# Attention by pairs of heads: row maxima and second pass of two heads at a time, maxima split on GpSimd, a shorter lead

## The chip, the cores and the metric

One Trainium2 chip, 8 cores. Every core runs the same program on its own batch of 512 tokens with 128 features; only the key maximum of the first layer looks at all batches. The metric is the device time of the slowest core in microseconds (us), the median of several executions.

## The reference, cut to what matters

The model is four residual layers: a Performer encoder, an attention and mixture-of-experts layer, a rotary causal attention, and the attention and mixture-of-experts layer again. The change touches the softmax attention of the last three (blocks L0, L1, L2 in the trace; L1 is the causal one):

```
# 16 heads of 8 features, 512 tokens
scores = einsum('bqhd,bkhd->bhqk', q, k) / sqrt(8)
# L1 only: q, k rotated (RoPE), scores of later keys set to -1e9
attn = softmax(scores, axis=-1)
out  = einsum('bhqk,bkhd->bqhd', attn, v)
```

## The kernel before, in words

`attention_front` makes q and k, splits each into three bf16 parts and stacks them, so that one bf16 matmul over 72 rows gives scores of fp32 quality. Rows 72 to 74 of the q stack hold the negated row maximum, again in three bf16 parts; the k stack has ones there. `attention_main` (line 1178) then works on 4 groups of 4 heads (`GH`), in two passes:

- **First pass** (`first_pass`, L1328): scores of 128 queries by up to 512 keys into one of three PSUM banks, `BANKS = (0, 1, 7)`; VectorE takes the row maximum from there (`maximum`, L1252). A group has 16 such units, ordered by query tile and then head. The causal block computes only the keys up to its query tile (128 to 512 of them) and adds a mask with a second small matmul (L1331).
- **The maxima.** After 16 units TensorE transposes the 128x16 maxima (`turn_max`, L1343), VectorE negates and splits them into three parts in four dependent steps (`split_max`, L1261 to L1267), and SyncE writes the parts with three DMAs into the stack (L1244).
- **Second pass** (`second_pass`, L1357): transposed scores, now with the maximum subtracted inside the matmul, of 128 keys for two heads into two of four PSUM banks; ScalarE turns both into exponentials in one instruction (`exponential`, L1295, up to 128x1024). A group has 8 such units, ordered by key tile (`kt = u // 2`) and then pair of heads.
- **Values** (`values`, L1373): for one key tile and all four heads, fp32 products with v, each head on its own 32 columns of the array, summed over the key tiles in bank 6. `copy_out` (ScalarE, L1303), `turn_out` (TensorE, L1382) and `context` (VectorE, L1275 and L1278) finish a group.

All of it is a software pipeline written out by hand. A slot n holds one second-pass unit and, `LEAD` slots ahead, two first-pass units; there are 32 slots with a second pass, and `LEAD` is 13 (15 in the causal block). So the first `LEAD` slots have a first pass alone, and the last `LEAD` a second pass alone. The list `uses` fixes the order in which the three banks are used (scores, turned maxima, turned outputs); each use may start when the third use before it has been read (`bank_free`). `values` come in slots 3, 5, 7 and 9 of a group, counted from its first second-pass slot; `copy_out` in slot 9 and `turn_out` in slot 11. Every engine executes in program order, so a wait holds back all that stands behind it on that engine.

On SyncE the stacks of groups 1 to 3 are loaded from DRAM first (L1233, six DMAs of 288 KB), then the maxima are sent group by group. GpSimd has nothing to do in this part. At the start of the lead `project_values` (L1389) makes v, in PSUM bank 4.

Of the kernel before, what the change touches and what calls it, by code (L numbers as in the profile page):

```python
# [8 lines left out]
BF16 = mybir.dt.bfloat16  # L9
# [5 lines left out]
P = 128  # L15
# [925 lines left out]
def attention_memory(nc, c, st, name):  # L941
# [7 lines left out]
    a["pt"] = st.sb(name + "_probs_t", [P, 4, 2, SEQ])  # L949
    a["ot"] = st.sb(name + "_out_t", [P, SEQ])  # L950
    a["mx"] = st.sb(name + "_row_max", [P, 2, GH * QT])
    a["mp"] = st.sb(name + "_max_parts", [GH * QT, 2, PARTS, P], BF16)
    a["mr"] = st.sb(name + "_max_rest", [GH * QT, P])
# [224 lines left out]
def attention_main(nc, block, st, name, causal, c, w, a, ps, ctx_all):  # L1178
# [3 lines left out]
    qs, ks, vs, pt, ot, mx, mp, mr, rec = (a[n] for n in ("qs", "ks", "vs", "pt", "ot", "mx", "mp", "mr", "rec"))  # L1182
    UNITS = 2 * QT
    MAXES = GH * QT
    OUT_BANK = 6
    LEAD = 15 if causal else 13
# [6 lines left out]
    for n in range(-LEAD, SLOTS + UNITS):  # L1193
        ahead = n + LEAD
        if ahead < SLOTS:
            uses += [("scores", ahead // UNITS, 2 * (ahead % UNITS) + half) for half in range(2)]
        if ahead % UNITS == 0 and 0 < ahead <= SLOTS:
            uses.append(("max", ahead // UNITS - 1))
        if n % UNITS == 3 and n > UNITS:
            uses.append(("out", n // UNITS - 1))  # L1200
# [7 lines left out]
    m_loaded = [st.sem(f"{name}max_loaded{g}") for g in range(GROUPS)]  # L1208
    m_step = st.sem(name + "max_split_step")
    m_split = st.sem(name + "max_split")  # L1210
# [9 lines left out]
    def first_query(kt):  # L1220
        return kt * P if causal else 0

# [7 lines left out]
    def _(sp):  # L1230
# [7 lines left out]
        for g in range(1, GROUPS):  # L1238
            load(g)
        for g in range(GROUPS):  # L1240

            sp.wait_ge(m_split, g + 1)
            for i in range(PARTS):
                sp.dma_start(qs[ROWS + i:ROWS + i + 1, g, :, :].rearrange("p h (i q) -> p (h i) q", i=QT),  # L1244
                             mp[:, g % 2, i, :]).then_inc(m_loaded[g], 16)

    @block.vector
    def _(dve):
        def maximum(g, u):
            i, h = u // GH, u % GH  # L1250
            dve.wait_ge(use_ready, order("scores", g, u) + 1)
            nc.vector.reduce_max(mx[:, g % 2, h * QT + i:h * QT + i + 1], ps[:, bank("scores", g, u), 0:keys(i)],  # L1252
                                 AX.X).then_inc(use_done, 1)

        def split_max(s):

            if s >= 2:
                dve.wait_ge(m_loaded[s - 2], 16 * PARTS)
            dve.wait_ge(use_ready, order("max", s) + 1)
            m = ps[0:MAXES, bank("max", s), 0:P]  # L1260
            nc.vector.tensor_scalar(mp[:, s % 2, 0, :], m, -1.0, None, ALU.mult).then_inc(m_step, 1)  # L1261
            dve.wait_ge(m_step, s * 2 + 1)
# [493 lines left out]
```

## Time and profile before

| | us |
|---|---|
| median of 3 executions (554.97 to 569.3) | 555.56 |
| profiled execution, its own time | 555.45 |
| its span, slowest core (the others from 546.7) | 553.6 |
| first maximum to last copy of the outputs, L0 | 188.27 to 249.76 |
| the same, L1 (causal) | 340.28 to 394.90 |
| TensorE busy / VectorE / ScalarE / GpSimd | 476.4 / 297.0 / 203.5 / 38.6 |

The three attention blocks are about a third of the span. Rows of a timeline give the start, the busy time and the number of instructions merged into a row; times count from the start of the span. Single matmuls show a latency that overlaps the next one, so the distance between starts tells what one costs TensorE.

### The profile page before, as it was taken

The page shows a single profiled execution, that of the slowest core. Times are in us where ns is not written, and L with a number is a line of the kernel's source. Part 1 is how long each engine was busy: PE and PEld are TensorE (multiplying, and loading weights), DVE is VectorE, ACT ScalarE, POOL GpSimd, SP SyncE. Part 2 cuts the span into 40 slices and gives each one's busy share as a digit, 9 for nine tenths or more (in the row PEclk, how much of TensorE's full clock was granted, in tenths as well). Part 3 has the DMA queues.
Part 4 walks back from the last instruction along what each step waited for, and adds up shares of the span by engine and source line. Part 5 has one row for each costly group of instructions (what it writes and reads, how often), then busy time and mean ns, then how long its engine had stood idle before and what let it go on. Part 6 is the DMA issues. An engine that isn't in the chain of part 4 may idle for free. (4 is left out here: it accounts for less than half of the span.)

```text
span 553.6 us, 6918 instructions; the slowest of 8 cores (546.7 to 553.6 us)
## 1 busy us (share of the span) xinstructions
PE 476.4 (86%) x2616; PEld 261.6 (47%) x2632; DVE 297.0 (54%) x723; ACT 203.5 (37%) x281; POOL 38.6 (7%) x66
## 2 busy tenths in 40 slices
PE   5999899997964789997999966899668999889996
PEld 4555466553743213315677743454322232447775
DVE  3697765846346799802311145885159993232111
ACT  1335343110020417683433303165440568443331
POOL 2100000620134000000000010000010000000000
PEclk8899999998986869998999997699986899989999
DMA  6877000000000540000000005500036000000000
GB/s 166 190 197 200 9 0 1 3 0 0 1 0 1 187 114 2 2 1 1 0 2 2 0 4 178 123 3 3 1 129 167 9 3 2 0 1 0 1 1 19
DMA packets 27870, 23.84 MB, mean 43 GB/s; under 512 B 4726, under 2 KB 25022, under 8 KB 27838
## 3 DMA queue, kind: packets, MB, share of 16 engines
q1 hardware_dynamic: 27838, 23.40, 15.9%
q8 instruction: 21, 0.34, 0.3%
q14 instruction: 11, 0.09, 0.1%
HBM read 15.81 MB, written 7.34 MB: 42 GB/s over the span
## 5 line engine op out<-in xcount | busy, mean ns | idle before, releaser
L1252 DVE TENSOR_REDUCE L_row_max<-ps 128x1 f32<-128x512 f32 (+3 forms) x192 | 106.4, 614 | 12.8 <-PE ps L1331 8.5
L1295 ACT ACTIVATE L_probs_t<-ps 128x1024 f32<-128x1024 f32 (+3 forms) x96 | 83.8, 918 | 70.3 <-PE ps L1357 47.1
L1328 PE MATMUL ps<-k_stack,q_stack 128*128 128x512 bf16 (+3 forms) x181 | 69.2, 417 | 11.8 <-DVE L_row_max L1252 5.0
L761 PE MATMUL ps<-a_wkp,m_yt 128*128 128x512 f32 x112 | 52.8, 599 | 0.0
L1357 PE MATMUL ps<-q_stack,k_stack 128*128 128x512 bf16 (+3 forms) x187 | 50.5, 357 | 2.1 <-ACT L_probs_t L1295 1.1
L1328 PEld LDWEIGHTS ps<-k_stack,q_stack 128*128 128x128 bf16 x192 | 19.6, 102 | 65.0 <-DVE L_row_max L1252 42.8
L508 DVE TENSOR_REDUCE m_tile_max<-ps 128x1 f32<-128x1024 f32 x32 | 39.0, 1220 | 20.8 <-PE ps L761 20.7
L1373 PE MATMUL ps<-L_probs_t,v_stack 128*32 128x512 f32 (+3 forms) x384 | 46.0, 551 | 1.0 <-ACT L_probs_t L1295 0.7
L73 PE MATMUL ps<-ones,identb 128*128 128x256 bf16 x192 | 26.6, 305 | 14.5 <-PEq L61 11.4
L1558 PE MATMUL ps<-L2e_xt,ffn_w 128*128 128x512 f32 x64 | 30.8, 626 | 0.9 <-ACT L2e_xt L1593 0.9
L1607 ACT ACTIVATE L2e_ht<-ps,ffn_b 128x512 f32<-128x512 f32 x32 | 21.6, 686 | 26.2 <-PE ps L1558 25.6
L1567 PEld LDWEIGHTS ps<-ffn_w,L0e_ht 128*128 128x128 f32 x256 | 29.7, 192 | 3.3 <-issue 3.3
L1567 PEld LDWEIGHTS ps<-ffn_w,L2e_ht 128*128 128x128 f32 x256 | 29.7, 192 | 3.3 <-issue 3.3
L1607 ACT ACTIVATE L0e_ht<-ps,ffn_b 128x512 f32<-128x512 f32 x32 | 21.6, 686 | 24.5 <-PE ps L1558 23.8
L73 PEld LDWEIGHTS ps<-ones,identb 128*128 128x128 bf16 x192 | 20.7, 109 | 19.5 <-issue 15.0
L1558 PE MATMUL ps<-L0e_xt,ffn_w 128*128 128x512 f32 x64 | 29.1, 597 | 0.9 <-ACT L0e_xt L1593 0.9
L761 PEld LDWEIGHTS ps<-a_wkp,m_yt 128*128 128x128 f32 x112 | 20.0, 190 | 20.8 <-issue 20.5
L1567 PE MATMUL ps<-ffn_w,L0e_ht 128*128 128x128 f32 x256 | 29.7, 275 | 0.0
L1567 PE MATMUL ps<-ffn_w,L2e_ht 128*128 128x128 f32 x256 | 29.7, 275 | 0.0
L1357 PEld LDWEIGHTS ps<-q_stack,k_stack 128*128 128x128 bf16 x192 | 15.6, 98 | 27.7 <-ACT L_probs_t L1295 16.2
L1687 DVE SCALAR_TENSOR_TENSOR L0e_acc<-ps,L0e_gate,L0e_acc 128x128 f32<-128x128 f32 x28 | 7.9, 344 | 34.1 <-PE ps L1567 34.0
L1687 DVE SCALAR_TENSOR_TENSOR L2e_acc<-ps,L2e_gate,L2e_acc 128x128 f32<-128x128 f32 x28 | 7.9, 345 | 34.1 <-PE ps L1567 34.0
(327 smaller groups left out, 573.7 us busy)
## 6 DMA issues: line engine op xcount, KB each, us to landing
L_q_parts<-L_front_parts SPq DMA_DIRECT2D x9, 384.0 KB, 3.9
L_k_parts<-L_front_parts SPq DMA_DIRECT2D x9, 384.0 KB, 4.0
q_stack<-L_q_parts SPq DMA_DIRECT2D x9, 288.0 KB
k_stack<-L_k_parts SPq DMA_DIRECT2D x9, 288.0 KB
x_every<-in_L_attn_a_x SPq DMA_DIRECT2D x8, 256.0 KB, 7.4
ffn_w<-in_L_ffn_W SPq DMA_DIRECT2D x1, 2048.0 KB
q_stack<-L_max_parts SPq DMA_DIRECT2D x36, 4.0 KB, 1.7
a_wk<-in_L_attn_a_Wk SPq DMA_DIRECT2D x1, 512.0 KB, 5.2
```

What stands on the lines that cost most here:

```text
L73: nc.tensor.matmul(ps[:, bank, 0:2 * P], c["identb"][:], c["ones"][:].bitcast(BF16), start=True, stop=True)
L508: v.tensor_reduce(tmax[:, n:n + 1], flat2(features(n)), AX.X, ALU.max).then_inc(max_done, 1)
L761: last = nc.tensor.matmul(banks[:, half, :], cols, weights[:, half * 512:(half + 1) * 512], start=True, stop=True)
L1252: nc.vector.reduce_max(mx[:, g % 2, h * QT + i:h * QT + i + 1], ps[:, bank("scores", g, u), 0:keys(i)], AX.X).then_inc(use_done, 1)
L1295: nc.scalar.activation(pt[:, u % 4, :, q0:SEQ], ps[:, 2 + 2 * (u % 2):4 + 2 * (u % 2), q0:SEQ], ACT.Exp, scale=scale).then_inc(exp_done, 1)
L1328: last = nc.tensor.matmul(ps[:, to, 0:keys(i)], qs[:, g, h, i * P:(i + 1) * P], ks[:, g, h, 0:keys(i)], start=True, stop=not causal)
L1357: last = nc.tensor.matmul(ps[:, pair, q0:SEQ], ks[:, t, h, kt * P:(kt + 1) * P], qs[:, t, h, q0:SEQ], start=True, stop=not causal)
L1373: last = nc.tensor.matmul(ps[32 * h:32 * h + 32, OUT_BANK, q0:SEQ], vs[:, t, kt, h, :], pt[:, 2 * (kt % 2) + h // 2, h % 2, q0:SEQ], start ...
L1558: nc.tensor.matmul(ps[:, UP_BANKS[f], :], w["w1"][:, e, f * P:(f + 1) * P], xt[:, par, :], start=True, stop=True).then_inc(up_ps, 1)
L1567: last = nc.tensor.matmul(ps[:, 4 + e % 2, i * P:(i + 1) * P], ht[:, e % 2, f, i * P:(i + 1) * P], w["w2"][:, e * FC + f, :], start=f == 0 ...
L1607: nc.scalar.activation(ht[:, e % 2, f, :], ps[:, UP_BANKS[f], :], ACT.Gelu_apprx_tanh, bias=w["b1"][:, e * FC + f:e * FC + f + 1]).then_in ...
L1687: last = v.scalar_tensor_tensor(dst, ps[:, 4 + e % 2, i * P:(i + 1) * P], gate[:, par, i, e:e + 1], acc[:, par, i, :], ALU.mult, ALU.add)
```

## The change

A group is now worked as two pairs of heads. First-pass units come in the order pair, query tile, head (`unit`), so that a pair's 8 maxima are complete after 8 units. GpSimd, not VectorE, splits them, before they are turned, in four dependent steps on 128x8; TensorE then turns the three parts together by a bf16 matmul with the identity (128x24 to 24x128), VectorE only negates the result, and one DMA writes it into the stack. The turn stands between the two first-pass units of a slot, three units after the pair's last one. The second pass runs through the four key tiles of one pair and then of the other. Values still take four heads at once, so the exponentials of the first pair are kept longer: eight buffers instead of four, five for the first pair and three for the second (`pt_slot`). Values move to slots 6, 8, 10 and 12 of a group, in the last group to 5, 6, 7 and 8; `copy_out` to slot 12 and `turn_out` to slot 13. `LEAD` becomes 9, and 11 in the causal block. The stack loads of groups 2 and 3 are issued behind the first and second DMA of maxima. `project_values` waits for all four copies of q to have left PSUM.

```
@@ 949
-    a["pt"] = st.sb(name + "_probs_t", [P, 4, 2, SEQ])
+    a["pt"] = st.sb(name + "_probs_t", [P, 8, 2, SEQ])
@@ 951,3
-    a["mx"] = st.sb(name + "_row_max", [P, 2, GH * QT])
-    a["mp"] = st.sb(name + "_max_parts", [GH * QT, 2, PARTS, P], BF16)
-    a["mr"] = st.sb(name + "_max_rest", [GH * QT, P])
+    a["mx"] = st.sb(name + "_row_max", [P, 2, 2 * QT])
+    a["mp"] = st.sb(name + "_max_parts", [P, 2, PARTS, 2 * QT], BF16)
+    a["mt"] = st.sb(name + "_max_parts_t", [PARTS * 2 * QT, 2, P], BF16)
+    a["mr"] = st.sb(name + "_max_rest", [P, 2 * QT])
@@ 1182
-    qs, ks, vs, pt, ot, mx, mp, mr, rec = (a[n] for n in ("qs", "ks", "vs", "pt", "ot", "mx", "mp", "mr", "rec"))
+    qs, ks, vs, pt, ot, mx, mp, mt, mr, rec = (a[n] for n in ("qs", "ks", "vs", "pt", "ot", "mx", "mp", "mt", "mr", "rec"))
@@ 1184
-    MAXES = GH * QT
+    MAXES = 2 * QT
+    PAIRS = 2 * GROUPS
@@ 1186
-    LEAD = 15 if causal else 13
+    LEAD = 11 if causal else 9
@@ 1196,4
-            uses += [("scores", ahead // UNITS, 2 * (ahead % UNITS) + half) for half in range(2)]
-        if ahead % UNITS == 0 and 0 < ahead <= SLOTS:
-            uses.append(("max", ahead // UNITS - 1))
-        if n % UNITS == 3 and n > UNITS:
+            uses.append(("scores", ahead // UNITS, 2 * (ahead % UNITS)))
+        if ahead % QT == 1 and QT < ahead <= SLOTS + 1:
+            uses.append(("max", ahead // QT - 1))
+        if ahead < SLOTS:
+            uses.append(("scores", ahead // UNITS, 2 * (ahead % UNITS) + 1))
+        if n % UNITS == 5 and n > UNITS:
@@ 1208
-    m_loaded = [st.sem(f"{name}max_loaded{g}") for g in range(GROUPS)]
+    m_loaded = [st.sem(f"{name}max_loaded{s}") for s in range(PAIRS)]
@@ 1210
-    m_split = st.sem(name + "max_split")
+    m_parts = st.sem(name + "max_parts_ready")
@@ 1222,0
+    def unit(u):
+        return (u % MAXES) // 2, 2 * (u // MAXES) + u % 2
+    def pt_slot(t, u):
+        j = t * QT + u % QT
+        return j % 5 if u < QT else 5 + j % 3
+    def values_slot(t, kt):
+        return t * UNITS + 6 + 2 * kt if t < GROUPS - 1 else t * UNITS + 5 + kt
+    def earlier_values(t, u):
+        users = [(t_, u_) for t_ in range(t + 1) for u_ in range(UNITS)
+                 if pt_slot(t_, u_) == pt_slot(t, u) and (t_, u_) < (t, u)]
+        return users[-1][0] * QT + users[-1][1] % QT + 1 if users else 0
@@ 1238,8
-        for g in range(1, GROUPS):
-            load(g)
-        for g in range(GROUPS):
-            sp.wait_ge(m_split, g + 1)
-            for i in range(PARTS):
-                sp.dma_start(qs[ROWS + i:ROWS + i + 1, g, :, :].rearrange("p h (i q) -> p (h i) q", i=QT),
-                             mp[:, g % 2, i, :]).then_inc(m_loaded[g], 16)
+        load(1)
+        for s in range(PAIRS):
+            sp.wait_ge(use_done, order("max", s) + 1)
+            g, h = s // 2, 2 * (s % 2)
+            sp.dma_start(qs[ROWS:ROWS + PARTS, g, h:h + 2, :].rearrange("p h (i q) -> p (h i) q", i=QT),
+                         mt[:, s % 2, :]).then_inc(m_loaded[s], 16)
+            if s < 2:
+                load(s + 2)
+    @block.gpsimd
+    def _(pool):
+        g = nc.gpsimd
+        for s in range(PAIRS):
+            pool.wait_ge(use_done, order("scores", s // 2, MAXES * (s % 2) + MAXES - 1) + 1)
+            if s >= 2:
+                pool.wait_ge(use_ready, order("max", s - 2) + 1)
+            parts = mp[:, s % 2, :, :]
+            g.tensor_copy(parts[:, 0, :], mx[:, s % 2, :]).then_inc(m_step, 1)
+            pool.wait_ge(m_step, s * 3 + 1)
+            g.tensor_tensor(mr[:], mx[:, s % 2, :], parts[:, 0, :], ALU.subtract).then_inc(m_step, 1)
+            pool.wait_ge(m_step, s * 3 + 2)
+            g.tensor_copy(parts[:, 1, :], mr[:]).then_inc(m_step, 1)
+            pool.wait_ge(m_step, s * 3 + 3)
+            g.tensor_tensor(parts[:, 2, :], mr[:], parts[:, 1, :], ALU.subtract).then_inc(m_parts, 1)
@@ 1250
-            i, h = u // GH, u % GH
+            (i, h), s = unit(u), 2 * g + u // MAXES
@@ 1252
-            nc.vector.reduce_max(mx[:, g % 2, h * QT + i:h * QT + i + 1], ps[:, bank("scores", g, u), 0:keys(i)],
+            if s >= 2 and u % MAXES == 0:
+                dve.wait_ge(m_parts, s - 1)
+            nc.vector.reduce_max(mx[:, s % 2, (h % 2) * QT + i:(h % 2) * QT + i + 1], ps[:, bank("scores", g, u), 0:keys(i)],
@@ 1255
-        def split_max(s):
+        def negate_turned(s):
@@ 1258
-                dve.wait_ge(m_loaded[s - 2], 16 * PARTS)
+                dve.wait_ge(m_loaded[s - 2], 16)
@@ 1260,8
-            m = ps[0:MAXES, bank("max", s), 0:P]
-            nc.vector.tensor_scalar(mp[:, s % 2, 0, :], m, -1.0, None, ALU.mult).then_inc(m_step, 1)
-            dve.wait_ge(m_step, s * 2 + 1)
-            nc.vector.scalar_tensor_tensor(mr[:], m, -1.0, mp[:, s % 2, 0, :], ALU.mult, ALU.subtract).then_inc(use_done, 1)
-            dve.wait_ge(use_done, order("max", s) + 1)
-            nc.vector.tensor_copy(mp[:, s % 2, 1, :], mr[:]).then_inc(m_step, 1)
-            dve.wait_ge(m_step, s * 2 + 2)
-            nc.vector.tensor_tensor(mp[:, s % 2, 2, :], mr[:], mp[:, s % 2, 1, :], ALU.subtract).then_inc(m_split, 1)
+            nc.vector.tensor_scalar(mt[:, s % 2, :], ps[0:PARTS * MAXES, bank("max", s), 0:P], -1.0, None,
+                                    ALU.mult).then_inc(use_done, 1)
@@ 1284
-                split_max(use[1])
+                negate_turned(use[1])
@@ 1291
-            kt, q0 = u // 2, first_query(u // 2)
+            q0 = first_query(u % QT)
@@ 1294,2
-            at(act, pv_done, t * QT + (kt - 1))
-            nc.scalar.activation(pt[:, u % 4, :, q0:SEQ], ps[:, 2 + 2 * (u % 2):4 + 2 * (u % 2), q0:SEQ],
+            at(act, pv_done, earlier_values(t, u))
+            nc.scalar.activation(pt[:, pt_slot(t, u), :, q0:SEQ], ps[:, 2 + 2 * (u % 2):4 + 2 * (u % 2), q0:SEQ],
@@ 1314
-            if u == 1 and t > 0:
+            if u == 4 and t > 0:
@@ 1320
-            i, h, to = u // GH, u % GH, bank("scores", g, u)
+            (i, h), to = unit(u), bank("scores", g, u)
@@ 1324
-            if g == 0 and u < GH:
+            if g == 0 and i == 0:
@@ 1341
-            pe.wait_ge(use_done, order("scores", s, MAXES - 1) + 1)
+            pe.wait_ge(m_parts, s + 1)
@@ 1343
-            nc.tensor.transpose(ps[0:MAXES, bank("max", s), 0:P], mx[:, s % 2, :], c["ident"][:]).then_inc(use_ready, 1)
+            nc.tensor.matmul(ps[0:PARTS * MAXES, bank("max", s), 0:P], mp[:, s % 2, :, :].rearrange("p j m -> p (j m)"),
+                             c["identb"][:], start=True, stop=True).then_inc(use_ready, 1)
@@ 1346,2
-            kt, q0 = u // 2, first_query(u // 2)
-            if u == 0:
+            kt, q0 = u % QT, first_query(u % QT)
+            if kt == 0:
@@ 1349
-                pe.wait_ge(m_loaded[t], 16 * PARTS)
+                pe.wait_ge(m_loaded[2 * t + u // QT], 16)
@@ 1355
-                h = 2 * (u % 2) + n
+                h = 2 * (u // QT) + n
@@ 1368
-            pe.wait_ge(exp_done, t * UNITS + (2 * kt + 2))
+            pe.wait_ge(exp_done, t * UNITS + (QT + kt + 1))
@@ 1374
-                                        pt[:, 2 * (kt % 2) + h // 2, h % 2, q0:SEQ],
+                                        pt[:, pt_slot(t, QT * (h // 2) + kt), h % 2, q0:SEQ],
@@ 1386,0
+            pe.wait_ge(a["act_kept"], GH)
@@ 1403,0
+            if ahead % QT == 1 and QT < ahead <= SLOTS + 1:
+                turn_max(ahead // QT - 1)
@@ 1406,5
-            if ahead % UNITS == 0 and 0 < ahead <= SLOTS:
-                turn_max(ahead // UNITS - 1)
-            if t > 0 and u == 1:
-                values(t - 1, QT - 1)
-            if t > 0 and u == 3:
+            if t > 0 and u == 5:
@@ 1412,2
-            if now and u % 2 == 1 and u > 1:
-                values(t, u // 2 - 1)
+            for t_ in range(GROUPS):
+                for kt in range(QT):
+                    if values_slot(t_, kt) == n:
+                        values(t_, kt)
```

## Rows read from the trace of the kernel before

**Rows 1.** The page, part 1 and one group of part 5: busy; mean ns; idle before.

```profile
PE 476.4 (86%) x2616; PEld 261.6 (47%) x2632; DVE 297.0 (54%) x723; ACT 203.5 (37%) x281; POOL 38.6 (7%) x66
...
L1252 DVE TENSOR_REDUCE L_row_max<-ps 128x1 f32<-128x512 f32 (+3 forms) x192 | 106.4, 614 | 12.8 <-PE ps L1331 8.5
```

**Rows 2.** Timeline of ScalarE: start us, busy us, instruction, count, idle before.

```profile
205.13 3.07 ACT L1295 ACTIVATE L_probs_t<-ps 128x1024 f32<-128x1024 f32 x3 [13.96 <-PE ps L1357]
...
244.09 3.90 ACT L1295 ACTIVATE L_probs_t<-ps 128x1024 f32<-128x1024 f32 x4 [0.43 <-PE ps L1357]
249.18 0.58 ACT L1303 COPY L_out_t<-ps 128x512 f32<-128x512 f32 x1 [1.19 <-PE ps L1373]
...
359.53 2.13 ACT L1295 ACTIVATE L_probs_t<-ps 128x1024 f32<-128x1024 f32 x2 [10.73 <-PE ps L1362]
...
394.32 0.58 ACT L1303 COPY L_out_t<-ps 128x512 f32<-128x512 f32 x1 [0.55 <-PE ps L1373]
...
432.92 3.10 ACT L1295 ACTIVATE L_probs_t<-ps 128x1024 f32<-128x1024 f32 x3 [14.37 <-PE ps L1357]
...
476.95 0.58 ACT L1303 COPY L_out_t<-ps 128x512 f32<-128x512 f32 x1 [1.19 <-PE ps L1373]
```

**Rows 3.** Timeline of VectorE, lead stretch of the first block.

```profile
188.27 10.95 DVE L1252 TENSOR_REDUCE L_row_max<-ps 128x1 f32<-128x512 f32 x18
199.13 0.27 DVE L1261 TENSOR_SCALAR L_max_parts<-ps 16x128 bf16<-16x128 f32 x1
...
200.00 0.28 DVE L1267 TENSOR_TENSOR L_max_parts<-L_max_rest,L_max_parts 16x128 bf16<-16x128 f32 x1
200.20 9.64 DVE L1252 TENSOR_REDUCE L_row_max<-ps 128x1 f32<-128x512 f32 x16
...
216.15 2.53 DVE L1252 TENSOR_REDUCE L_row_max<-ps 128x1 f32<-128x512 f32 x4 [0.29 <-PE ps L1328]
```

**Rows 4.** Timeline of TensorE with both passes, same block.

```profile
214.72 1.07 PE L1373 MATMUL ps<-L_probs_t,v_stack 128*32 128x512 f32 x8
...
215.95 0.59 PE L1357 MATMUL ps<-q_stack,k_stack 128*128 128x512 bf16 x2
...
216.38 0.59 PE L1328 MATMUL ps<-k_stack,q_stack 128*128 128x512 bf16 x2
...
217.55 1.06 PE L1373 MATMUL ps<-L_probs_t,v_stack 128*32 128x512 f32 x8
...
221.06 0.63 PE L1382 MATMUL ps<-ident,L_out_t 128*128 128x128 f32 x4 [0.33 <-DVE L_row_max L1252]
```

**Rows 5.** Timeline of the causal block, TensorE's reduced widths and one VectorE run.

```profile
354.50 6.73 DVE L1252 TENSOR_REDUCE L_row_max<-ps 128x1 f32<-128x128 f32 x16
...
369.48 0.22 PE L1328 MATMUL ps<-k_stack,q_stack 128*128 128x128 bf16 x1
...
369.59 0.59 PE L1357 MATMUL ps<-q_stack,k_stack 128*128 128x512 bf16 x2
...
378.58 0.39 PE L1328 MATMUL ps<-k_stack,q_stack 128*128 128x512 bf16 x1
...
378.86 0.59 PE L1357 MATMUL ps<-q_stack,k_stack 128*128 128x512 bf16 x2
```

**Rows 6.** Windows of the lead: length, busy (count) per engine, granted clock, DMA share.

```profile
200.00:204.00 4.00, 3.45 (x7) 0.60 (x7) 4.00 (x8) 0.00 (x0) 0.00 (x0) 0.50 0.41 88
204.00:208.00 4.00, 3.61 (x14) 1.20 (x15) 4.00 (x8) 2.77 (x3) 0.00 (x0) 0.92 0.00 0
```

**Rows 7.** Timeline of GpSimd: small copies, and dependent additions of 128x512.

```profile
111.00 0.22 POOL L465 COPY stack_rows_of_part<-identb 32x24 bf16<-32x24 bf16 x1
...
151.71 1.26 POOL L475 TENSOR_TENSOR x_every<-x_every,a_ln_g 128x512 f32<-128x512 f32 x1 [1.23 <-DVE x_every L138]
153.06 1.27 POOL L477 TENSOR_TENSOR x_every<-x_every,a_ln_b 128x512 f32<-128x512 f32 x1
```

**Rows 8.** The page, part 6: the maxima's DMAs, KB, us to landing.

```profile
q_stack<-L_max_parts SPq DMA_DIRECT2D x36, 4.0 KB, 1.7
```

## The prediction, made before the changed kernel ran

> **What bounds the kernel now.** The page comes first [rows 1]: TensorE is busy 86% of the span, VectorE 54%. Neither number decides, because the three attention blocks change their limit as they go; so I read the engines' timelines stage by stage. In the lead of block L0, VectorE runs without a gap: 18 maxima in 10.95 us, then 16 in 9.64, which is 0.60 each, and a split takes 199.13 to 200.20, 1.07 us [rows 3]. The lead is bound by VectorE; 26 units and one split stand before the first exponential at 205.13 [rows 2]. Once values have begun, TensorE is the limit: two matmuls of 512 columns start 0.43 apart, so one costs 0.213, and one call of values starts 2.83 after the last [rows 4]. Two slots hold eight such matmuls, 1.71, so a call of values costs 1.12 with its fill. VectorE idles 0.29 in each such period [rows 3]. After the last first-pass unit ScalarE (four exponentials in 3.90, 0.975 each [rows 2]) and TensorE (0.43 + half of 1.12 = 0.99 a slot) are nearly equal. L2 repeats L0: first exponential to last copy is 44.05 us in both [rows 2].
>
> **The lead, non-causal.** 18 units instead of 26 stand before the first exponential, and one negation instead of a split. The negation is the first step of the old split on 24 rows instead of 16; I take its 0.27 [rows 3]. Gain 8 x 0.60 + 1.07 - 0.27 = 5.6: first exponential at 199.5.
>
> **GpSimd's chain.** No row has a 128x8 subtraction there. Below: nothing but 0.1 for each step, 0.75 with four hand-overs. Nearest: a small copy takes 0.22, and dependent additions start 1.35 apart with 1.26 busy, so a hand-over is 0.09 [rows 7]. Four steps of 0.2, four hand-overs: 1.1 us, my value; above, twice what VectorE needed (199.13 to 200.28 [rows 3]), 2.3. Is it covered? From the pair's last maximum VectorE still has three maxima, 1.8 us, and the turn needs 1.1 plus some 0.35 to be written: covered in the lead by 0.35. With values running, TensorE has 2.6 us of work between the pair's last unit and the turn (1.12 + 7 x 0.213), against about 0.95 for the last maximum and 1.1: covered too.
>
> The Trainium skill (GPSIMD Engine Reference, Engine selection) advises against elementwise work there, as about twice as slow as VectorE for two inputs. That rule would make the chain 2.3 us; the copy of 0.22 against VectorE's 0.21 to 0.28 does not show it at this size, where the fixed part rules.
>
> **Both passes, non-causal.** Values start in slot 6, so slots 0 to 5 are bound by VectorE: 12 x 0.60 + 0.27 = 7.5, and 0.5 for two slots that begin at the half clock: the clock was 0.50 in 200 to 204 and came back only as the second pass joined [rows 6]. Exponential 6 at 207.5. Slots 6 to 22: 17 x 0.853 + nine calls of values x 1.12 = 24.6; four turns of maxima at 0.15 (two 128-column matmuls start 0.11 apart with the next [rows 5], plus the fill) 0.6; two output turns at 0.63 [rows 4] 1.3. Exponential 23 at 234.0. Five tail slots at 1.0: exponential 28 at 239.0, against 244.09 [rows 2].
>
> **The end, non-causal.** Here part of the gain is given back. Slots 28 to 32 each carry values, and the output turn of slot 13 of a group stands before the last group's first. It waits for a copy that stands behind exponential 28 on ScalarE: 239.0 + 0.98 + 0.58 = 240.6; turn to 241.25; then TensorE alone is the limit: values 1.12, second pass 0.43, values 1.12, second pass 0.43, two values 2.24: 246.6, against a last copy at 249.18 [rows 2]. **Gain 2.6 us in each of L0 and L2.**
>
> **The causal block.** Its units are short: 16 maxima in 6.73, 0.42 each [rows 5]. Lead gain: 8 x 0.42 + 1.07 - 2 x 0.27 = 3.9. But the three maxima behind a pair's last now are two of 128 keys and one of 256, 0.95 us in place of 1.8, so the turn comes 0.65 late, twice in the lead: -1.3. The unit ahead of the first second pass is 512 wide at the half clock: -0.5. Lead gain 2.1, from 359.53 [rows 2] to 357.4. Later: eight more first-pass units beside the second pass, each 0.11 to 0.28 on TensorE by width [rows 5], mean 0.195: 1.6. Slots 0 to 5 bound by VectorE and the late turn: 1.0. TensorE reaches the turn 1.1 us after the pair's last unit when no values stand between, 1.6 with the narrow ones, 2.0 with wider ones, and needs 2.0: stalls of 0.9, 0.4 and 0.1 in slots 6, 14 and 22, 1.4 in sum. Half clock 0.5. Cheaper turns -0.2. The end has the same wait for the copy, paid by slack that the old tail had. Sum 4.3 lost, 2.1 gained: **2.2 us slower in L1.** Here TensorE, which was nearly full, gets work that the lead used to hold.
>
> **At nothing.** Buffers: an exponential reuses one whose values stand at least a slot earlier in TensorE's order, so it waits for nothing new. DMAs: 24 instead of 36, landing 1.7 after issue [rows 8]; a pair's maxima are turned four slots (over 5 us) before use. The first is issued at about 195.3, behind only the loads of group 1, and needed at 198.7. The loads of groups 2 and 3 move behind the first and second of them, to about 195.6 and 200.9 in L0, and are wanted in slots 7 and 15, over 10 us later. On GpSimd the bias addition of L1's end now stands behind the chains; the last of them ends some 10 us before its reader. The wait in `project_values` is over when TensorE gets there (the q copies precede the first maximum). VectorE's saved 2 us after the lead lie where it idles.
>
> **Sum.** 2 x -2.6 + 2.2 = -3.0 on a profiled execution of 555.45, which stands at the median of 555.56: **552.6 us**.
>
> **The rivals.**
> *A, the causal stalls don't show* (chain near 0.75, clock up at once): L1 at 0, the others at -3.2 each: 549. For it: small GpSimd steps; against: the 1.1 us of work before the turn is short of any such chain.
> *B, slower: the chain takes VectorE's place as the bound.* At 2.1 us, one more than assumed, the turn holds TensorE at `m_parts` with both passes behind it. Non-causal: three turns late by 0.64 and four by 0.45, 3.7 a block; causal 7.9: 15.3 in all, 568. It decides from a chain of 1.5 us, where the sum is zero. For it: GpSimd ran no chain of small steps before, and 2.4 ns a column in the wide addition [rows 7]; against: the 0.22 copy.
> *C, the half clock lasts through the six slots without values.* Four matmuls at 0.427 are 1.71 a slot against 1.20: 2.5 more in L0 and L2, 3.4 in L1: 561. For it: 0.50 at the lead's end; against: it rose as the second pass joined [rows 6].
> The Trainium skill (TensorE: Matmul & The Clock Gate, Part 1) says that activity releases the throttle, and these slots are active; by that C is unlikely.
> *D, the maxima arrive late*, behind a load on the same engines: the second pass starts as late as 1 to 2 us behind, the gain halves: 554.5. Against: the margin of 1.7.
> *E, the earlier start is not real*: the lead is as long as before for a wait that I missed: the price of the ends remains, 558.
>
> **How the numbers follow.** Forecast 0.44 (550.5 to 555.5), A 0.18, B 0.13, C 0.10, D 0.08, E 0.07. The range 546.5 to 561 leaves out B's greater part and a fast end of A. Two per cent is 11.1 us, about what a measurement of this kernel can tell from no change: faster than 544.4 needs everything at once, 0.05; over 566.7 is B's upper half and stray stalls, 0.07; the rest 0.88.
>
> **What would show it.** The first exponential of L0 11.2 us after the first maximum, not 16.9; a GpSimd chain of 1.1; no idle of VectorE before the negation in L0 but 0.6 in L1's lead; TensorE waiting for GpSimd in L1's slots 6 and 14; a wait for L1303 of some 0.9 before the last group's values; blocks L0 and L2 shorter by 2.6, L1 longer by 2.2. A chain over 1.5 us, or L1 equal or shorter, would make it wrong.

## The result, and the profile after

The changed kernel takes **549.12 us** (median of 7 executions, 548.27 to 567.45) against 555.56 before. The ratio is 0.988 (95% interval 0.9855 to 0.9903), so it is 6.7 us faster, 5.4 to 8.1. Forecast were 3.0. The time lies in the range and the direction is right, but the forecast gain is less than half of what came. (In some executions part of the eight cores runs several per cent longer at a lower granted clock; ratios leave such executions out, means given for fewer than eight cores leave such cores out, and a run without a ratio had too few other executions.)

The page of the changed kernel, its first part and the group that answers to the maxima of [rows 1]:

```profile
PE 474.0 (87%) x2644; PEld 263.7 (48%) x2644; DVE 290.2 (53%) x699; ACT 205.2 (38%) x281; POOL 57.3 (10%) x162
...
L1294 DVE TENSOR_REDUCE L_row_max<-ps 128x1 f32<-128x512 f32 (+2 forms) x192 | 108.3, 614 | 18.0 <-PE ps L1367 10.4
```

TensorE and ScalarE are busy within 2.5 us of before, VectorE 7 less and GpSimd 19 more (the splits have moved). The 192 maxima cost what they cost before, 614 ns each in the mean. The gain is in the order of the work, so it has to be looked for stage by stage. Timeline of ScalarE on the slowest core, number 5, whose span is 546.5 us (start, busy, instruction, count, idle before). It answers to [rows 2]:

```profile
199.85 1.02 ACT L1331 ACTIVATE L_probs_t<-ps 128x1024 f32<-128x1024 f32 x1 [8.44 <-PE ps L1394]
...
236.08 3.90 ACT L1331 ACTIVATE L_probs_t<-ps 128x1024 f32<-128x1024 f32 x4 [0.39 <-PE ps L1394]
...
246.49 0.59 ACT L1339 COPY L_out_t<-ps 128x512 f32<-128x512 f32 x1 [1.19 <-PE ps L1410]
...
353.36 1.02 ACT L1331 ACTIVATE L_probs_t<-ps 128x1024 f32<-128x1024 f32 x1 [8.43 <-PE ps L1399]
...
392.17 0.59 ACT L1339 COPY L_out_t<-ps 128x512 f32<-128x512 f32 x1 [0.55 <-PE ps L1410]
...
424.84 1.02 ACT L1331 ACTIVATE L_probs_t<-ps 128x1024 f32<-128x1024 f32 x1 [8.60 <-PE ps L1394]
...
471.49 0.59 ACT L1339 COPY L_out_t<-ps 128x512 f32<-128x512 f32 x1 [1.19 <-PE ps L1410]
```

Predicted for L0 were 199.5 for the first exponential and 246.6 for the last copy. Both are met within 0.4 us, but partly by luck: this core's first maximum stands at 187.66, 0.61 earlier than the 188.27 from which the forecast counted. From the first maximum the exponential came after 12.2 us (forecast 11.2) and the copy after 58.8 (58.3). The larger error is in where the old kernel stood. Measured the same way on all eight cores, from a block's first maximum to its first exponential (lead) and from there to the start of its last copy (mean over cores, us):

| | L0 | L1 | L2 |
|---|---|---|---|
| before | 17.62 + 44.43 = 62.05 | 19.24 + 34.77 = 54.01 | 18.22 + 44.03 = 62.25 |
| after | 11.84 + 46.79 = 58.63 | 17.41 + 38.87 = 56.28 | 11.97 + 46.73 = 58.70 |
| difference | -3.4 | +2.3 | -3.55 |
| predicted | -2.6 | +2.2 | -2.6 |

The three blocks give 4.7 us. The other stretches between the first block's front and the end differ by -0.65 together. They hold no changed instruction but the wait in `project_values`, and the order of one GpSimd addition at the end of L1. The stretch before L0, all of it unchanged code, differs by -1.5. That sums to 6.9, the difference of the mean spans (550.15 and 543.3). On the two slowest cores alone, 0 before and 5 after, the blocks give only 3.2 us (176.9 and 173.7 in sum), close to the forecast 3.0. That match would be luck: which core is slowest changes from one execution to the next, so the means are used from here on.

Lead of L0, core 5, VectorE and then GpSimd. It answers to [rows 3]:

```profile
187.66 2.47 DVE L1294 TENSOR_REDUCE L_row_max<-ps 128x1 f32<-128x512 f32 x4
190.84 4.28 DVE L1294 TENSOR_REDUCE L_row_max<-ps 128x1 f32<-128x512 f32 x7 [0.71 <-PE ps L1364]
195.04 0.27 DVE L1302 TENSOR_SCALAR L_max_parts_t<-ps 24x128 bf16<-24x128 f32 x1
195.24 1.26 DVE L1294 TENSOR_REDUCE L_row_max<-ps 128x1 f32<-128x512 f32 x2
```

```profile
193.39 0.19 POOL L1278 CAST L_max_parts<-L_row_max 128x8 bf16<-128x8 f32 x1 [16.75 <-DVE L_row_max L1294]
193.66 0.20 POOL L1280 TENSOR_TENSOR L_max_rest<-L_row_max,L_max_parts 128x8 f32<-128x8 f32 x1
193.93 0.19 POOL L1282 CAST L_max_parts<-L_max_rest 128x8 bf16<-128x8 f32 x1
194.20 0.20 POOL L1284 TENSOR_TENSOR L_max_parts<-L_max_rest,L_max_parts 128x8 bf16<-128x8 f32 x1
```

The chain takes 1.01 us from its first start to its last end (1.1 predicted), the negation 0.27 as predicted, and VectorE does not idle before it: the chain is covered here. TensorE does wait for the chain at the turn, 0.68 us there, but it is not the limit in this stretch. VectorE's one idle time, 0.71, is one that the sum did not have.

In the causal block the same negation does wait. Timeline of VectorE (the second turn, which is the last of the lead, and the third) and of TensorE (the second turn), core 5:

```profile
351.58 0.28 DVE L1302 TENSOR_SCALAR L_max_parts_t<-ps 24x128 bf16<-24x128 f32 x1 [0.36 <-PE ps L1379]
...
355.86 0.28 DVE L1302 TENSOR_SCALAR L_max_parts_t<-ps 24x128 bf16<-24x128 f32 x1 [0.60 <-PE ps L1379]
```

```profile
351.31 0.23 PE L1379 MATMUL ps<-identb,L_max_parts 128*24 128x128 bf16 x1 [0.56 <-POOL L_max_parts L1284]
```

The end of L0 on TensorE. It waits for the copy of group 2 ahead of that group's turn, 0.23 us on each of the eight cores where some 0.9 was forecast, and then runs full, as predicted:

```profile
240.52 0.66 PE L1419 MATMUL ps<-ident,L_out_t 128*128 128x128 f32 x4 [0.23 <-ACT L_out_t L1339]
241.10 1.07 PE L1410 MATMUL ps<-L_probs_t,v_stack 128*32 128x512 f32 x8
...
244.17 2.25 PE L1410 MATMUL ps<-L_probs_t,v_stack 128*32 128x512 f32 x16
```

### The profile page after: what moved, and what is told of

It reads as the page before. It is cut to its first block and busy times, and to the rows that moved or that the text cites. A ratio compares the mean times of both kernels' runs of the same rounds, so it can differ in the third digit from the quotient of the medians.

```text
span 546.5 us, 7078 instructions; the slowest of 8 cores (540.8 to 546.5 us)
## 1 busy us (share of the span) xinstructions
PE 474.0 (87%) x2644; PEld 263.7 (48%) x2644; DVE 290.2 (53%) x699; ACT 205.2 (38%) x281; POOL 57.3 (10%) x162
## 5 line engine op out<-in xcount | busy, mean ns | idle before, releaser
L1294 DVE TENSOR_REDUCE L_row_max<-ps 128x1 f32<-128x512 f32 (+2 forms) x192 | 108.3, 614 | 18.0 <-PE ps L1367 10.4
L1331 ACT ACTIVATE L_probs_t<-ps 128x1024 f32<-128x1024 f32 (+1 forms) x96 | 85.3, 918 | 63.3 <-PE ps L1394 39.0
L1364 PE MATMUL ps<-k_stack,q_stack 128*128 128x512 bf16 (+2 forms) x192 | 67.8, 388 | 9.3 <-DVE L_row_max L1294 5.2
L1394 PE MATMUL ps<-q_stack,k_stack 128*128 128x512 bf16 (+1 forms) x192 | 52.4, 359 | 0.5 <-ACT L_probs_t L1331 0.5
L73 PE MATMUL ps<-ones,identb 128*128 128x256 bf16 x192 | 28.4, 318 | 14.6 <-PEq L61 11.4
L1596 PE MATMUL ps<-L0e_xt,ffn_w 128*128 128x512 f32 x64 | 29.1, 597 | 0.9 <-ACT L0e_xt L1631 0.9
L1596 PE MATMUL ps<-L2e_xt,ffn_w 128*128 128x512 f32 x64 | 29.1, 597 | 0.9 <-ACT L2e_xt L1631 0.9
```

The source lines that it names most:

```text
L73: nc.tensor.matmul(ps[:, bank, 0:2 * P], c["identb"][:], c["ones"][:].bitcast(BF16), start=True, stop=True)
L1294: nc.vector.reduce_max(mx[:, s % 2, (h % 2) * QT + i:(h % 2) * QT + i + 1], ps[:, bank("scores", g, u), 0:keys(i)], AX.X).then_inc(use_don ...
L1331: nc.scalar.activation(pt[:, pt_slot(t, u), :, q0:SEQ], ps[:, 2 + 2 * (u % 2):4 + 2 * (u % 2), q0:SEQ], ACT.Exp, scale=scale).then_inc(exp ...
L1364: last = nc.tensor.matmul(ps[:, to, 0:keys(i)], qs[:, g, h, i * P:(i + 1) * P], ks[:, g, h, 0:keys(i)], start=True, stop=not causal)
L1394: last = nc.tensor.matmul(ps[:, pair, q0:SEQ], ks[:, t, h, kt * P:(kt + 1) * P], qs[:, t, h, q0:SEQ], start=True, stop=not causal)
L1596: nc.tensor.matmul(ps[:, UP_BANKS[f], :], w["w1"][:, e, f * P:(f + 1) * P], xt[:, par, :], start=True, stop=True).then_inc(up_ps, 1)
```

## The experiments

The theory is that the gain inside the blocks is the shorter lead, which pairs make possible, and that pairs by themselves cost time in the causal block. The question behind it is where the other 3.7 us come from. Stretches are means over cores, as lead + rest (rest is the stretch from the first exponential to the last copy), in the order L0, L1, L2. "The mix" is the first version below.

**Pairs in L0 and L2 only.** The two functions of before stand beside the new ones and serve L1:

```
-    a = attention_memory(nc, c, st, name)
+    a = (attention_memory_by_fours if rope else attention_memory)(nc, c, st, name)
-    attention_main(nc, block, st, name, rope, c, w, a, ps, ctx_all)
+    (attention_main_by_fours if rope else attention_main)(nc, block, st, name, rope, c, w, a, ps, ctx_all)
```

> The two non-causal blocks as in the changed kernel, the causal block with the whole attention code of the kernel before (groups of four, lead 15). Theory 1 (TensorE is full once values run; the shorter lead helps where it frees VectorE-bound time and hurts the causal block, whose mean over the cores went from 54.0 to 56.3 us from first maximum to last copy): blocks add up, 2.3 us faster than the changed kernel, about 546.8 us, L1 back at 54.0. Theory 2 (the causal figures are the clock's, or what L1 loses is given back behind it): 549 us, as the changed kernel.

Measured: ratio 0.9907 (0.9874 to 0.994), executions of 547.07 to 552.94. By the total this is neither theory's number; by the blocks it is the first's: L0 11.99 + 46.67, L1 19.24 + 34.79 = 54.03, L2 11.79 + 46.69. L1 is back at its old length to 0.02 us. Run again:

> The mix once more (L0 and L2 by pairs, L1 by fours), to stand on one chip beside the next two. By the blocks measured so far (58.7 + 54.0 + 58.5 us) 2.3 us below the changed kernel's 58.4 + 56.5 + 58.7: ratio to before 0.985 to 0.988. If the earlier 0.9907 was no matter of the chip: 0.990.

Ratio 0.9835 (0.9778 to 0.9891), just under the range that was expected; L1 again 19.24 + 34.79. By the blocks this is the best version, 171.2 and 171.0 us for the three against 173.6 of the changed kernel and 178.3 of before. The ratios of the two runs enclose that of the changed kernel, so by the slowest core's time alone its lead is not shown. By the spans averaged over all cores, each against the kernel before beside it, it is 7.6 and 8.8 us shorter, where the changed kernel is 5.4 to 6.0 (further down).

**Pairs with the old lead.** One line of the changed kernel:

```
-    LEAD = 11 if causal else 9
+    LEAD = 15 if causal else 13
```

> The changed kernel with the leads of before (13 slots, causal 15); pairs, GpSimd split, eight buffers stay. Theory 1 (the gain is the lead): L0 and L2 lose 8 maxima of lead (4.8 us), get 1.7 back on TensorE: about 3 us longer each than in the changed kernel, L1 about 1 us shorter; some 554 to 556 us. Theory 2 (the gain is the cheaper handling of the maxima, off VectorE): most of it stays, 550 us.

Measured: 1.0093 (1.0058 to 1.0128), slower than before and than either theory had it (550 to 556). L0 61.86, L2 62.20, both as before within 0.2; L1 21.39 + 37.67 = 59.06, 5.05 longer. Pairs cost nothing in the full blocks and 5 us in the causal one, where 1 us less than the changed kernel had been expected; the shorter lead then gives 3.2, 2.8 and 3.5. Waits of engines in L1 of this kernel, core 0 (engine, what it waits for: total us, times, longest):

```profile
PEld ps L1379 <- POOL L_max_parts L1284: 4.3, 6, 1.0
DVE L_max_parts_t L1302 <- PE ps L1379: 4.0, 6, 1.5
PE ps L1379 <- POOL L_max_parts L1284: 2.8, 6, 0.7
```

TensorE stands at the turn six times, and VectorE behind it: a pair's last units are 512 keys wide, the three behind them 128 and 256, too short to cover 1.0 us of GpSimd.

**Fours with a short lead**, the opposite half, on the kernel before:

```
-    LEAD = 15 if causal else 13
+    LEAD = 13 if causal else 11
```

> The kernel before with both leads two slots shorter (11 and 13), groups of four and all else as before. Theory 1: L0 and L2 each gain 4 x 0.60 on the lead and lose 4 x 0.213 and a little on TensorE, 1.4 net; L1 gains 1.7 and loses 0.8: 3.7 in all, 551.9 us. Theory 2: no gain without the pairs, 555.5 us.

Measured: 1.0157 (1.0131 to 1.0182), slower, where I expected a gain. The lead of L0 and L2 shortened by only 0.4 and 0.9, and the rest of these blocks grew by 3.6 and 6.9: L0 17.23 + 48.05, L1 18.44 + 35.94, L2 17.33 + 50.92. Waits in L0, core 2, and the first of them on TensorE's timeline:

```profile
PEld ps L1357 <- DMA q_stack<-L_max_parts: 6.8, 4, 2.9
PE ps L1357 <- DMA q_stack<-L_max_parts: 4.8, 4, 2.4
```

```profile
205.21 1.03 PE L1357 MATMUL ps<-q_stack,k_stack 128*128 128x512 bf16 x2 [2.39 <-DMA q_stack<-L_max_parts]
```

Every group's second pass waits for its maxima's DMAs, once a group. By fours the maxima are complete only 8 slots after the group's first unit, and turn, split and three DMAs follow. By pairs they are complete after 4, and one DMA follows. The pairs with the old lead show that the cheaper handling gains nothing by itself. How much of it the short lead needs is not shown: no run has pairs with the old split.

**A delay put in on purpose.** Five VectorE writes of 128x512 ahead of L0's statistics, on the kernel before, to see whether time added in one place is kept or lost further on:

```
+            for k in range(5 if clear_stack else 0):
+                v.memset(a["idle"][:, k, :], 0.0)
```

> The kernel before with five added VectorE fills of 128x512 (about 0.43 each) ahead of the statistics of L0's front: all that follows starts some 2.2 us later, nothing else changes. Theory A (stretches outside the attention blocks have fixed lengths): 557.8 us, and the expert stretches and fronts keep their lengths. Theory B (TensorE's clock in those stretches depends on when they fall, and so part of the measured gain comes from there): the total moves by something else than 2.2, by 1 us or more, and L2's 14.60 us from the experts' input to the gates turns into 12.90 on some cores.

Measured: 1.004 (1.0023 to 1.0057), +2.2 us, as Theory A had it; the fills themselves took 0.54 us from start to start, 2.7 in all. Nothing is multiplied on the way to the end. But Theory B had one thing right. From the experts' input to the gates in L2 a core takes either 14.60 or 12.90 us; it was 14.60 on all 8 cores before and on 4 of 8 here. Windows of that stretch in the changed kernel, core 4 and then core 5 (us, busy and count of each engine, granted clock, DMA share, GB/s):

```profile
476.56:480.00 3.44, 2.61 (x4) 1.15 (x5) 0.00 (x0) 2.75 (x3) 0.00 (x0) 0.74 0.00 0
480.00:484.00 4.00, 4.00 (x15) 2.18 (x14) 0.35 (x2) 2.06 (x3) 0.00 (x0) 0.79 0.00 0
```

```profile
481.24:485.00 3.76, 2.93 (x7) 1.44 (x8) 0.00 (x0) 3.49 (x5) 0.00 (x0) 1.00 0.00 0
485.00:489.00 4.00, 4.00 (x16) 2.22 (x15) 2.06 (x11) 1.33 (x2) 0.00 (x0) 1.00 0.00 0
```

The same instructions cost 1.7 us more where TensorE is at its lower level for part of them (granted clock 0.74 and 0.79 against 1.00). In the changed kernel 3 cores of 8 show it. So a part of the unchanged stretches' 0.65 is this, and a delay far ahead of it can bring it about as well.

**Both kernels again**, for scatter of the stretches:

> The changed kernel again, on one chip with the runs beside it. Theory A (the unchanged first stretch was short by chance: its mean over the cores was 173.9 us in the first profile of the changed kernel, 175.4 in that of before, 177.0 to 177.9 in three others): ratio to before 0.990 to 0.992, that is 4.7 us of attention and little else, and a first stretch as long as in the run of before beside it. Theory B (the change shortens the rest too): 0.988 again, first stretch again 1.5 us shorter.

> The kernel before, for its profile on the same chip. Theory A: first stretch within 0.5 us of the changed kernel's beside it; the 14.60 us from the experts' input to the gates in L2 may be 12.90 on some cores. Theory B: first stretch 1.5 us longer. L0 62.0, L1 54.0 and L2 62.2 from first maximum to last copy in either case.

The changed kernel: 0.9891 (0.9848 to 0.9933), L0 58.38, L1 56.54, L2 58.69, 14.60 on 4 cores. Before: 62.0, 54.0 and 62.3 on six cores, 14.60 on 6 of 8. The start to the front of L0 took 173.99 and 174.81, after 173.85 and 175.39 in the first pair. The ratio repeats; the 1.5 us of that stretch became 0.8. Two more pairs of both kernels served this question alone:

> The changed kernel. Theory A (the unchanged stretches only scatter): ratio 0.990 to 0.992. Theory B (they are shorter with the change): 0.987 to 0.989.

> The kernel before. Theory A: mean first stretch over the cores within the scatter of the changed kernel's two beside it, about 174 to 177 us; Theory B: about 1.5 us longer than both of them.

> The changed kernel. Theory A: its first stretch differs from f1's by as much as from f2's. Theory B: the two of the changed kernel agree, and both lie under those of before. In both, 14.60 us from the experts' input to the gates in L2 on 3 or 4 of 8 cores, against 6 to 8 in the kernel before.

> The kernel before, a second time. Theory A: mean first stretch within the scatter of the changed kernel's two beside it; Theory B: about 1.5 us longer than both, and equal to that of the other run of before.

After 175.63 and 174.78, before 174.74 and 174.39: now before is the shorter. Over four profiles each the means are 174.56 and 174.83. The 1.5 us is scatter, and Theory A of these texts stands for it; 14.60 us came on 2 and 2 cores after, fewer than the 3 or 4 expected, and on 5 and 5 before. None of these gave a ratio.

What repeats of the 6.7 can be read from all the executions that count. The spans, averaged over the eight cores of an execution, are 550.15 before (one execution) and 544.17 after (four) in the first pair, 549.74 (three) and 544.36 (three) in the second, 549.21 (three) and 543.48 (one) in the third: 6.0, 5.4 and 5.7 us. The 6.9 of the two profiles came in part by chance. The time of the slowest core fell by 0.8 to 0.9 us more than these means, in the first two pairs, as it lies 5.3 and 5.0 us above its mean span before and 4.4 and 4.2 after.

**The turn one slot later in the causal block:**

```
+    TURN = 2 if causal else 1
-        if ahead % QT == 1 and QT < ahead <= SLOTS + 1:
+        if ahead % QT == TURN and QT < ahead <= SLOTS + TURN:
```

> The changed kernel, in the causal block the turn of the maxima one slot later (between the first-pass units of the slot after), so that five units instead of three stand behind a pair's last. Theory 1 (L1 is longer by TensorE's and VectorE's waits for GpSimd): L1 falls from 56.3 to about 54, total 2 us below the changed kernel. Theory 2 (L1 is longer because wide and narrow units alternate slot by slot, and a wide value product stands where ScalarE has only a narrow exponential): L1 within 0.7 us of 56.3.

Measured: 0.9846 (0.9798 to 0.9895). L1 16.02 + 38.56 = 54.58, 1.7 shorter than the changed kernel; L2 58.77, unchanged. The waits in L1 on core 5 shrink to

```profile
PEld ps L1380 <- POOL L_max_parts L1285: 1.0, 2, 0.6
PE ps L1380 <- POOL L_max_parts L1285: 0.3, 1, 0.3
```

from 3.0 (4 times) and 1.9 (4 times) in the changed kernel on the same core. Run again:

> The later turn in L1 once more. By its blocks (58.6 + 54.6 + 58.8) 0.6 us above the mix. If its 0.9846 comes from the clock between the blocks, it stays below the mix in spite of longer blocks.

L1 16.04 + 38.6, 546.0 at best, no ratio. Moving the turn gives back 1.7 of the 2.3 us that L1 lost, 1.4 of them in the lead and only 0.3 in the rest.

It gives back more behind L1. From L1's last copy to the first ScalarE instruction of L2's front took 11.40 to 11.42 us on all 40 cores of five profiles with fours in L1 (before, the delay, the three mixes), and 11.43 to 11.44 on all eight with the later turn. In the changed kernel's four profiles it took 12.35 to 13.51 on 15 of 32 cores. Five microseconds of this stretch, before on core 1 and after on core 4, each from 4 us behind the copy, in the columns of [rows 6]:

```profile
395.17:400.17 5.00, 3.28 (x31) 2.74 (x29) 2.23 (x12) 0.00 (x0) 1.14 (x1) 1.00 0.04 7
390.67:395.67 5.00, 3.26 (x17) 2.40 (x17) 2.23 (x12) 0.00 (x0) 0.19 (x1) 0.50 0.03 6
```

So the causal block by pairs also costs time in unchanged code behind it, through the clock: 0.5 to 0.9 us in the mean of a profile. Why the clock falls there is not shown. Against the changed kernel run beside it the later turn is 3.3 us shorter in mean span (541.05 and 544.36): 2.0 in L1, 0.8 here and 0.6 in L2's experts (14.60 us on 1 core instead of 4).

**The chain twice as long.** GpSimd does the four steps, and then the same four again, before the turn:

```
+            steps = [lambda: g.tensor_copy(parts[:, 0, :], mx[:, s % 2, :]),
+                     ...
+                     lambda: g.tensor_tensor(parts[:, 2, :], mr[:], parts[:, 1, :], ALU.subtract)] * 2
```

> The changed kernel with GpSimd's four steps done twice, the chain then 2.1 us instead of 1.07. The prediction's rival B priced a chain of 2.1: 3.7 us more in L0 and L2 each, 7.9 in L1 less the 2.7 of stalls that it already has there: 10 to 13 us over the changed kernel, 561. If the turn is covered better than I reckoned: under 5 us over, 553.

Measured: 573.83 at best, 25 us above the changed kernel and 13 and 21 above what was expected; no ratio. On four cores L0 took 65.4, L1 64.9, L2 65.7: +6.8, +8.6, +7.0. Waits in L0, core 0:

```profile
PEld ps L1380 <- POOL L_max_parts L1281: 12.1, 8, 2.0
PE ps L1380 <- POOL L_max_parts L1281: 7.9, 8, 1.7
DVE L_max_parts_t L1303 <- PE ps L1380: 6.0, 8, 2.5
```

1.07 us more at each of 8 turns is 8.6 a block; 6.8 and 7.0 of it show in the full blocks, all of it in the causal one. By an estimate from these numbers a turn has some 0.2 us to spare in L0 and L2 (8.6 less 6.8 or 7.0, over 8 turns) and nothing in L1.

**The chain half as long.** The second and third steps are left out and the third part is zero, so that part of the computation (the lowest bits of the maxima) is missing:

```
-            pool.wait_ge(m_step, s * 3 + 1)
-            g.tensor_tensor(mr[:], mx[:, s % 2, :], parts[:, 0, :], ALU.subtract).then_inc(m_step, 1)
...
+            g.tensor_tensor(parts[:, 1, :], mx[:, s % 2, :], parts[:, 0, :], ALU.subtract).then_inc(m_parts, 1)
```

> The changed kernel with two of GpSimd's four steps; the third part of each maximum is left out (zero) and the second rounded from the difference, so it computes less. The chain is then 0.5 us. Theory 1 (a chain of 1.07 is covered in L0 and L2 but for about 0.1 a turn, and not in L1): L0 and L2 at most 0.8 shorter each, L1 about 2 shorter, 545.5 to 547. Theory 2 (the chain is on the path in all blocks as the doubled one was, 7 us a block for 1.07): 3 us shorter in each block, 540.

There is no ratio. On four cores: L0 58.4 (-0.3), L2 58.6 (-0.1), L1 55.2 (-1.0), near Theory 1, which had 2 for L1. In the full blocks 1.0 us is just covered; in L1 it is not.

**The end one slot earlier** in L0 and L2, on the version with fours in L1: group 2's last values in slot 11, its copy and turn one slot ahead.

```
+        if t == GROUPS - 2 and not causal:
+            return t * UNITS + (6, 8, 9, 11)[kt]
```

> The mix, with the last values of group 2 in slot 11 of the group instead of 12 and copy-out and output turn one slot earlier there, in L0 and L2 only. Theory 1 (the wait of the last group's values for the copy behind exponential 28 is idle TensorE time, 0.9 us a block): each of L0 and L2 0.5 to 0.9 shorter, 1.0 to 1.8 in all. Theory 2 (the end is full of TensorE work, the wait only moves): under 0.3.

Measured: 0.9859 (0.9754 to 0.9964). L0 11.94 + 46.66, L2 11.84 + 46.75, no change. TensorE's wait for the copy is still there, 0.54 now where the mix has 0.23, and 0.4 us further from the end. Core 2:

```profile
239.33 0.66 PE L1447 MATMUL ps<-ident,L_out_t 128*128 128x128 f32 x4 [0.54 <-ACT L_out_t L1367]
```

Theory 2 holds: the wait moves and the end does not. What else holds the end was not isolated.

## Why the prediction was right in direction and wrong in size

**The step that failed is "Gain 2.6 us in each of L0 and L2": the length of the old blocks was mis-sized.** It should have read 3.4 and 3.55, which is 1.75 of the 3.7 us missed. The prediction took the old lead from core 0, 16.86 us, and then said that L2 repeats L0 [rows 2, 3]. Core 0 has the shortest L0 lead of all eight; the others read 17.1 to 18.0, the mean is 17.62. L2's lead is 17.90 on that very core and 18.22 in the mean; only the part behind the first exponential (44.05, 44.03) repeats. The reason stands in the timelines of VectorE. On core 0 it runs without a gap while TensorE does `project_values`; on six of the other seven it stands idle, as on core 1:

```profile
187.75 8.46 DVE L1252 TENSOR_REDUCE L_row_max<-ps 128x1 f32<-128x512 f32 x14 [0.85 <-PE ps L1328]
```

In the first 4 us of the lead the granted clock was 1.00 on core 0 and 0.63 on core 1. That idle time is 0.52 in the mean in L0 before and 0.9 in L2. The new leads have it too, 0.45 and 0.6, which is why they came out as 11.84 and 11.97 against 11.2. So the sum left it out on both sides, and most of it cancels: the lead became shorter by 5.8 and 6.3, forecast 5.6. In L0 the larger part of the miss is the price of the rest, +2.4 against the forecast 3.0; in L2 (rest +2.7) it is the lead.

**The rest lies outside the blocks**, which the prediction put at nothing. Net 0.65 us is in stretches that share no changed instruction: the experts of L2 (14.60 on 3 cores in place of 8, -1.1), the way from L1's last copy to L2's front (+0.9), and smaller ones. The +0.9 belongs to the pairs in L1, as the later turn and the mixes show. The -1.1 goes the same way in four profiles each (14.60 on 11 of 32 cores after, 24 before), but a mere delay gives it too, and no run ties it to a part of the change. With 0.65 the sum is 5.35, and the mean spans of all executions say 5.4 to 6.0. Another 0.8 to 0.9 is that the slowest core stood nearer to the mean; whether that comes from the change is not shown. What then remains of the 6.7 is about 0.5, of the size of the scatter; it stays open.

**GpSimd's chain**: 1.01 us against 1.1; the small copy of [rows 7], 0.22, was a good stand-in for each step. The Trainium skill (GPSIMD Engine Reference, Engine selection) puts elementwise work with two inputs there at about half VectorE's speed. At 128x8 the two subtractions took 0.20 each and the two copies 0.19, so the chain of 2.3 us did not come. (It doubled all four steps, though only two have two inputs.) This is no test of that rule at equal shape, as VectorE's 0.21 to 0.28 are for 128 elements a partition.

**Both passes** in L0, core 5: exponential 28 stands at 239.0, as predicted, but again the block began 0.6 earlier; counted from the first maximum it is 51.3 against 50.7. From exponential 6 to 23 the kernel took 26.4 us, forecast 26.5. In 200 to 204 us the granted clock was 0.93, where before had 0.50 [rows 6]: rival C's 561 is out. On core 2 the clock stayed at 0.51 in the first 4 us of the second pass, and its block is the longest of the eight, 59.6.

**The end**: the wait for L1339's copy stands in the trace, but measures 0.23 on TensorE where some 0.9 was forecast. The copy ends the block 7.5 us after exponential 28, forecast 7.6, so the price of the end came out by a full TensorE and not by that wait. That it could be mended by an earlier turn is refuted by the early end.

**The causal block**: predicted +2.2, measured +2.3, lead -1.8 (predicted -2.1) and rest +4.1 (predicted +4.3). The sums fit better than their parts. Stalls of 0.9, 0.4 and 0.1 were forecast in slots 6, 14 and 22, 1.4 in all. Measured on core 5 are 0.40 in slots 2 and 6 and none later, 0.8 in all, beside 0.56 at each of the two turns of the lead. The later turn took away these stalls and 1.7 us, but left the rest at 38.56, still 3.8 above the 34.77 of before. On core 0 TensorE idles 2.7 us in the rest against 1.4 before, 1.3 of it for copies of outputs. The remainder is work and clock, and was not split further. That pairs cause the whole loss is shown by fours in L1 (-2.3); the late turn explains most of it, through the lead.

**At nothing**: as forecast, TensorE waits for no DMA of maxima in the blocks, which is rival D's end. (Half of the 3.0 off 555.56 would be 554.1 and not the 554.5 given there.)

**Rival B was priced too low.** At 2.1 us I gave 3.7, 3.7 and 7.9, in sum 15.3; the doubled chain cost 6.8, 7.0 and 8.6, in sum 22.4. The cover at a turn was put at 0.35 in the lead and 0.55 with values; by these runs it is about 0.2, and none in L1. Had GpSimd's steps been half as fast, the change would have been some 19 us slower than the kernel before (573.83 against 553.96 to 555.22 beside it, one execution). The forecast rested on the small copy's row more than its text lets on.

**Rival A** gave 549, which is the time that came, but by luck: its reason is false, as L1 did lose 2.3.

## What to carry to other kernels

Take the length of a stretch from all cores before subtracting from it; the slowest core is not the typical one in every stretch, and a block's repeat is to be compared in each of its parts. Look at unchanged code behind a change too: its clock can answer. Splitting a batch of dependent preparation (here maxima by pairs, not fours) pays through the lead that it allows, not by itself: alone it was even or slower, and a shorter lead alone (by two slots) was slower too. Where units differ in width, what covers a chain in the wide case may not in the narrow one, so choose the order, or the turn's slot, for each case.

## What the runs showed of the hardware

- A dependent 128x8 step on GpSimd costs 0.27 us from start to start, 0.19 to 0.20 of it busy, in the chain of four steps (1.01 us) and in the doubled one (2.07 us) alike.
- The same stretch of experts takes 12.90 or 14.60 us, differing among cores of one execution; the longer one goes with a granted clock of 0.74 and 0.79 in its first 7 us. The causal lead has two such lengths in the changed kernel, 16.97 and 18.13, with a granted clock of 0.82 to 0.85 and of 0.50 in its last 4 us.
- Behind L1 the same stretch took 11.4 us where the granted clock of its middle 5 us was 1.00, and also where it was 0.69; it took 12.35 to 13.51 where the clock there was 0.50; a turn one slot later in the block ahead of it was enough to bring back 11.4 on all eight cores.
- The stretch before L0, unchanged in all kernels, has means over cores from 173.85 to 175.63 us in eight profiles of the two kernels, and up to 177.9 in those of the experiments (180.7 with the delay in it); single cores of the eight lie from 171.7 to 179.2. A difference of two profiles below some 2 us in total is not evidence unless it is found in the stretches that changed.
